# Fewer TensorE tile shapes in the attention maxima, paired and packed maxima jobs, and bias rows made by matmuls

## What was changed

- The halo tile's 64-row maxima jobs are stacked: two heads share a bank, at partitions 0 and 64. Short pieces of several heads are packed side by side in one bank. The last tile's pieces are 512, 461 and 128 keys instead of 512, 333 and 256. There are 17 maxima jobs in each of the eight groups of the causal layer, where there were 24 (first chunk) and 20 (second).
- The mask matmul uses all 128 rows of the identity and of the mask for the halo tile too.
- The single-column matmuls into partition 96 become 97-column matmuls into partitions 0 to 96 (96 leading zero columns in `nmb`), and the transposes likewise write from partition 0 on.
- All eight groups of the causal layer use "row" tokens; before, two did. The window layer keeps four of each.
- Of the nine bias rows ScalarE makes four, GpSimd five, and they are made earlier in the order. Four instead of six jobs of the second group stand in the head, and the value projections are spread over slots 3 to 15 instead of 4 to 20.
- The loads of the side tensors for the third layer also wait for the window layer's bias-row DMAs. The two setup products of the third layer are placed one unit earlier in the order.

```diff
+Job = namedtuple("Job", "parts count width slot step piece")
+Part = namedtuple("Part", "h base rows query col key width cover")
+
+
 def max_slot(h, i):
 
-    return QH * (FULL if i == 0 else (i - 1) % FULL) + h
+    return QH * (FULL if i == 0 else (i - 1) % FULL) + (h if i else h // 2)
+
+
+def max_base(h, i):
+
+    return 0 if i else WINDOW * (h % 2)
+
+
+def causal_pieces(end, rows):
+
+    cuts = [0] + [end - rows - (end - rows) % BANK] * (end - rows >= BANK) + [end]
+    if end > 2 * BANK:
+        cuts = [0, BANK, end - rows, end]
+    return list(zip(cuts, cuts[1:]))
 
 
 def causal_ring_jobs(c):
@@ -88,20 +105,25 @@
     for i in CHUNKS[c]:
         rows = ROWS[i]
         end = S + BEFORE + AT[i] + rows
-        cuts = list(range(0, end, BANK)) + [end]
-        if cuts[-1] - cuts[-2] < rows:
-            cuts[-2] = end - HALF
-        for piece, (c0, c1) in enumerate(zip(cuts, cuts[1:])):
-            mask = (0, c1 - c0 - rows, rows) if c1 == end else None
-            jobs.append((rows, 1, c1 - c0, i, piece, ((AT[i], 0, c0, c1 - c0, mask),)))
-    return jobs
+        pieces = causal_pieces(end, rows)
+        stacked = 1 if i else 2
+        for piece, (c0, c1) in enumerate(pieces):
+            m = c1 - c0
+            mask = lambda at: (0, at + m - rows, rows) if c1 == end else None
+            count = min(QH // stacked, BANK // m)
+            for at in range(0, QH, stacked * count):
+                heads = range(at, at + stacked * count)
+                parts = tuple(Part(h, max_base(h, i), rows, AT[i], m * n, c0, m, mask(m * n))
+                              for n in range(count) for h in heads[stacked * n:stacked * (n + 1)])
+                jobs.append((at + stacked * count, Job(parts, count, m, max_slot(at, i), 1, piece)))
+    return [job for _, job in sorted(jobs, key=lambda one: one[0])]
 
 
 def window_ring_jobs(c):
     w = P + WINDOW
     tiles = [i for i in CHUNKS[c] if i]
-    return [(P, FULL, w, tiles[0], 0,
-             tuple((AT[i] - WINDOW, w * n, S + AT[i] - WINDOW, w, (0, w * n, w)) for n, i in enumerate(tiles)))]
+    return [Job(tuple(Part(h, 0, P, AT[i] - WINDOW, w * n, S + AT[i] - WINDOW, w, (0, w * n, w))
+                      for n, i in enumerate(tiles)), FULL, w, max_slot(h, tiles[0]), QH, 0) for h in range(QH)]
...
-AT_ONCE = ((0, 0), (0, 1))
+AT_ONCE = tuple((g, q) for g in range(2) for q in range(4))
...
     if (g, q) not in (AT_ONCE if jobs_of is causal_ring_jobs else AT_ONCE_NEAR):
         return [("shift", g, q)]
-    tiles = sorted({i for job in jobs_of(g) for i in range(job[3], job[3] + job[1])})
-    return [("row", g, q, i) for i in tiles]
-
-
-FIRST_JOBS = 6
+    return [("row", g, q, i) for i in CHUNKS[g] if i or jobs_of is causal_ring_jobs]
+
+
+FIRST_JOBS = 4
...
                 pool.tensor_copy(v1[:, :, :, DH], keep[:, 0:nblk].unsqueeze(2).broadcast_to([P, nblk, H])).then_inc(v_ready, 1)
+                for blk in range(KEPT_BY_ACT, nblk):
+                    pool.tensor_scalar(kept_row[:, blk], (vrow if blk else vrow0)[:], keep[:, blk:blk + 1], None,
+                                       ALU.mult).then_inc(v_ready, 1)
...
             elif what == "ring":
-                g_, q, h, j = args
+                g_, q, j = args
                 wait_stacked(g_, q)
-                rows = ring_jobs[g_][j][0]
-                for query, c, key, m, cover in ring_jobs[g_][j][5]:
+                for h, base, rows, query, c, key, m, cover in ring_jobs[g_][j].parts:
                     if cover:
                         m0, to, mn = cover
-                        pe.matmul(bk[0:rows, to:to + mn], identb[0:rows, 0:rows], mask[0:rows, m0:m0 + mn], start=True,
-                                  stop=False, skip_group_check=True)
-                    ins = pe.matmul(bk[0:rows, c:c + m], qs[q][0:KR, h, query:query + rows],
+                        pe.matmul(bk[base:base + rows, to:to + mn], identb[:, 0:rows], mask[:, m0:m0 + mn],
+                                  start=True, stop=False, skip_group_check=True)
+                    ins = pe.matmul(bk[base:base + rows, c:c + m], qs[q][0:KR, h, query:query + rows],
                                     ks[q][0:KR, h, key:key + m], start=cover is None, stop=True, skip_group_check=True)
             elif what == "shift":
                 pe.wait_ge(max_ready, shift_at[tuple(args)] + 1)
                 slots = slots_of(args[0])
-                ins = pe.transpose(bk[0:slots, 0:P // 2].bitcast(BF16), nmb[:, args[1] % 2, 0:slots], identb[:])
+                ins = pe.transpose(bk[0:KR + slots, 0:P // 2].bitcast(BF16), nmb[:, args[1] % 2, 0:KR + slots], identb[:])
             elif what == "row":
                 g_, q, i = args
                 if token == rows_of(g_, q)[0]:
                     pe.wait_ge(max_ready, shift_at[g_, q] + 1)
                 for h in range(QH):
-                    slot = max_slot(h, i)
-                    ins = pe.matmul(bk[KR:KR + 1, h * P:h * P + ROWS[i]], nmb[:, q % 2, slot:slot + 1], identb[:, 0:ROWS[i]],
+                    slot, base = max_slot(h, i), max_base(h, i)
+                    ins = pe.matmul(bk[0:KR + 1, h * P:h * P + ROWS[i]], nmb[:, q % 2, slot:slot + KR + 1],
+                                    identb[:, base:base + ROWS[i]],
                                     start=True, stop=True, skip_group_check=True)
...
                 act.wait_ge(rows_loaded, 16 * nrows)
-                for blk in range(nblk):
+                for blk in range(KEPT_BY_ACT):
                     act.activation(kept_row[:, blk], (vrow if blk else vrow0)[:], ACT.Copy, scale=keep[:, blk:blk + 1])\
                        .then_inc(v_ready, 1)
...
                     slot = max_slot(0, i)
-                    act.dma_start(qs[q][KR:KR + 1, :, q0:q0 + ROWS[i]],
-                                  nmT[slot:slot + QH, q % 2, 0:ROWS[i]]).then_inc(shift_loaded[q % 2], 16)
+                    if i:
+                        act.dma_start(qs[q][KR:KR + 1, :, q0:q0 + ROWS[i]],
+                                      nmT[KR + slot:KR + slot + QH, q % 2]).then_inc(shift_loaded[q % 2], 16)
+                    for b in range(0 if i else 2):
+                        act.dma_start(qs[q][KR:KR + 1, b::2, q0:q0 + ROWS[i]],
+                                      nmT[KR + slot:KR + slot + QH // 2, q % 2, WINDOW * b:WINDOW * (b + 1)])                           .then_inc(shift_loaded[q % 2], 16)
                     q0 += ROWS[i]
...
                 dve.memset(nmx[:], UNUSED).then_inc(cleared, 1)
+                dve.memset(nmb[:], 0.0).then_inc(cleared, 1)
                 dve.memset(banks[:, OUT, :], 0.0).then_inc(cleared, 1)
...
             elif what == "ring":
-                g_, q, h, j = args
-                rows, n, wd, i0, piece, _ = ring_jobs[g_][j]
-                slot = max_slot(h, i0)
-                dst = nmx[0:rows, q % 2, slot:slot + QH * (n - 1) + 1:QH, piece]
-                src = bk[0:rows, 0:n * wd].rearrange("p (t n) -> p t n", t=n)
+                g_, q, j = args
+                _, n, wd, slot, step, piece = ring_jobs[g_][j]
+                dst = nmx[:, q % 2, slot:slot + step * (n - 1) + 1:step, piece]
+                src = bk[:, 0:n * wd].rearrange("p (t n) -> p t n", t=n)
                 dve.tensor_reduce(dst, src, AX.X, ALU.max, negate=True).then_inc(ring.done["v"], 1)
-                if h == QH - 1 and j == len(ring_jobs[g_]) - 1:
+                if j == len(ring_jobs[g_]) - 1:
                     dve.wait_ge(*ring.emptied(token))
                     n = shift_at[g_, q]
                     if n >= 2:
                         dve.wait_ge(*ring.filled(turned_by(shifts[n - 2])))
                     slots = slots_of(g_)
-                    dve.tensor_reduce(nmb[:, q % 2, 0:slots], nmx[:, q % 2, 0:slots], AX.X, ALU.min).then_inc(max_ready, 1)
+                    dve.tensor_reduce(nmb[:, q % 2, KR:KR + slots], nmx[:, q % 2, 0:slots], AX.X, ALU.min).then_inc(max_ready, 1)
             elif what == "shift":
                 g_, q = args
                 n = shift_at[g_, q]
                 if n >= 2 and shift_count[shifts[n - 2][1:]]:
                     dve.wait_ge(shift_loaded[q % 2], shift_count[shifts[n - 2][1:]])
                 slots = slots_of(g_)
-                dve.tensor_copy(nmT[0:slots, q % 2, :], bk[0:slots, 0:P // 2].bitcast(BF16)).then_inc(ring.done["v"], 1)
+                dve.tensor_copy(nmT[KR:KR + slots, q % 2, :], bk[KR:KR + slots, 0:P // 2].bitcast(BF16))\
+                   .then_inc(ring.done["v"], 1)
...
-               "written": stack_done,
+               "written": stack_done, "rows_in": [(shift_loaded[tok[2] % 2], shift_count[tok[1:]]) for tok in shifts[-NQ:]],
...
 EARLY_VALS = 6
+KEPT_BY_ACT = 4
...
-    head = first[:-ND] + [t for t in second if t not in flips + norms] + first[-ND:] + norms + begun[:2] + flips + begun[2:]
```

(29 more changed lines are left out.)

## What the kernel has to compute

```python
# layer 0: causal self-attention plus context, then an MLP
q, k, v = heads(ln(x) @ w_qkv + b_qkv); kc, vc = heads(ctx @ w_ckv + b_ckv)
s = q @ cat(k, kc).T * scale;  s = where((j >= t) | (j <= i), s, -inf)
x = x + softmax(s) @ cat(v, vc);  x = x + gelu(ln(ln(x)) @ w1 + b1) @ w2 + b2
# layer 1: linear attention over the context, and window attention (64 back)
lin = phi(q @ Wqf) @ sum(phi(k)^T v) / normalizer
allowed = (j <= i) & (j >= i - 64)
x = x + cat(lin, softmax(where(allowed, q @ kw.T * scale, min)) @ vw) @ Wout
# layer 2: cross-attention, its scores times a given 1024 x 77 weight per head, masked, then a layer norm
x = ln(x + softmax(where(mask, -inf, (q @ k.T * scale) * weights)) @ v @ Wo.T + bo)
# layer 3: cross-attention with heads of 64
x = x + softmax(rms(x) @ wq @ k.T) @ v @ wo
```

## Baseline

| quantity | before |
|---|---|
| time, median of three | 381.76 us (380.4 to 381.78) |
| profiled execution: its time | 382.86 us |
| its span on the slowest core (core 2) | 381.2 us |
| spans of the eight cores | 376.3 to 381.2 us |
| mean granted TensorE clock, by core | 0.985 to 1.000 |
| PE busy | 347.6 us (91%) |
| PEld (weight loads) | 235.3 us (62%) |
| DVE | 250.9 us (66%) |
| ACT | 196.0 us (51%) |
| POOL | 121.6 us (32%) |
| chain that ended last | PE 70%, DVE 13%, ACT 7%, issue 4%, DMA 4% |

### One profiled run, no edit

One profiled execution on the slowest core, in us unless ns is written; L12 is line 12 of the kernel. 1 busy time (PEld: TensorE's weight loads), 2 busy tenths in 40 slices (PEclk: granted clock), 3 DMA queues, 4 the chain that ended last, 5 costly groups with the idle time before them and its releaser, 6 DMA issues.

```text
span 381.2 us, 7550 instructions; the slowest of 8 cores (376.3 to 381.2 us)
## 1 busy us (share of the span) xinstructions
PE 347.6 (91%) x2811; PEld 235.3 (62%) x2811; DVE 250.9 (66%) x601; ACT 196.0 (51%) x340; POOL 121.6 (32%) x192
## 2 busy tenths in 40 slices
PE   5997889989989999889999989989979999989995
PEld 2555434434434444439897765767656778878994
DVE  3666879888988998117575765654127684497841
ACT  1364025636766657787254559635525544344560
POOL 3144001020634161321412375618704201223550
PEclk9998899999999999999999999989999999999999
DMA  7479997860000000000004999871670000000000
GB/s 170 138 126 127 128 128 81 245 213 2 3 0 2 2 0 2 4 0 4 2 0 62 106 107 109 171 232 45 207 275 0 2 1 3 2 0 0 2 29 28
DMA packets 16458, 26.26 MB, mean 69 GB/s; under 512 B 2650, under 2 KB 11802, under 8 KB 15650
## 3 DMA queue, kind: packets, MB, share of 16 engines
q1 hardware_dynamic: 16246, 25.76, 36.2%
q10 hardware_dynamic: 176, 0.02, 0.0%
HBM read 16.49 MB, written 0.53 MB: 45 GB/s over the span
## 4 chain that ended last, share of the span: by engine, by line
PE 70%; DVE 13%; ACT 7%; issue 4%; DMA 4%; POOL 1%; ACTq 0%; POOLq 0%; DVEq 0%
PE banks L800 10%; PE banks L776 8%; PE banks L740 7%; PE banks L245 7%; DVE nmx_causal L1040 5%; PE banks L713 5%; PE banks L1206 4%; PE banks L282 3%; PE banks L730 3%; PE banks L738 3%; PE banks L1870 2%; PE banks L2173 2%; PE banks L825 2%; DMA qs_window<-nmT_window 2%; DMA qs_window<-parts_window 2%
## 5 line engine op out<-in xcount | busy, mean ns | idle before, releaser
L1040 DVE TENSOR_REDUCE nmx_causal<-banks 64x1 f32<-64x512 f32 (+5 forms) x176 | 88.5, 549 | 10.4 <-PE banks L740 8.6
L924 ACT ACTIVATE probs_causal<-banks 128x640 f32<-128x640 f32 (+3 forms) x84 | 64.9, 799 | 37.8 <-PE banks L776 24.0
L740 PE MATMUL banks<-ks_causal,qs_causal 96*64 96x512 bf16 (+5 forms) x176 | 56.6, 337 | 2.5 <-DVE nmx_causal L1040 1.5
L776 PE MATMUL banks<-qs_causal,ks_causal 97*128 97x256 bf16 (+4 forms) x256 | 41.1, 270 | 2.9 <-ACT probs_causal L924 2.9
L800 PE MATMUL banks<-probs_causal,v_causal 128*17 128x256 f32 (+4 forms) x512 | 39.0, 377 | 1.4 <-ACT oT_causal L935 1.2
L647 POOL TENSOR_SCALAR_AFFINE_SELECT probs_causal<-probs_causal 128x512 f32<-128x512 f32 (+3 forms) x24 | 13.3, 554 | 82.6 <-ACT probs_causal L924 82.5
L776 PEld LDWEIGHTS banks<-qs_causal,ks_causal 97*128 97x128 bf16 (+1 forms) x256 | 22.4, 100 | 12.9 <-ACT probs_causal L924 6.1
L740 PEld LDWEIGHTS banks<-ks_causal,qs_causal 96*128 96x128 bf16 (+1 forms) x176 | 17.4, 100 | 20.6 <-DVE nmx_causal L1040 9.8
L647 POOL TENSOR_SCALAR_AFFINE_SELECT probs_window<-probs_window 128x512 f32<-128x512 f32 (+1 forms) x40 | 21.7, 549 | 19.5 <-ACT probs_window L924 17.8
L1040 DVE TENSOR_REDUCE nmx_window<-banks 128x2 f32<-128x384 f32 x32 | 17.3, 557 | 10.5 <-PE banks L740 10.3
L738 PEld LDWEIGHTS banks<-below,identb 128*128 128x128 bf16 (+1 forms) x80 | 7.9, 98 | 20.4 <-DVE nmx_causal L1040 13.9
(11 more groups left out here) (259 smaller groups left out, 724.6 us busy)
## 6 DMA issues: line engine op xcount, KB each, us to landing
ks_causal<-parts_causal SPq DMA_DIRECT2D x24, 137.6 KB
fs_weighted<-in_fside SPq DMA_DIRECT2D x4, 616.0 KB, 7.0
raw_ff<-in_L_xattn_w SPq DMA_DIRECT2D x2, 1024.0 KB, 7.2
qs_causal<-parts_causal SPq DMA_DIRECT2D x24, 72.0 KB
qs_window<-parts_window SPq DMA_DIRECT2D x24, 64.0 KB, 4.6
ks_window<-parts_window SPq DMA_DIRECT2D x12, 99.2 KB
xk_causal<-in_x_keys SPq DMA_DIRECT2D x2, 512.0 KB, 6.3
wk_folded<-in_L_xattn_wk SPq DMA_DIRECT2D x1, 1024.0 KB, 6.2
```

Source lines behind the costliest of these rows:

```text
L740: ins = pe.matmul(bk[0:rows, c:c + m], qs[q][0:KR, h, query:query + rows], ks[q][0:KR, h, key:key + m], start=cover is None, stop=True, sk ...
L776: ins = pe.matmul(banks[0:nk, at + side, o:o + n], ks[q][0:kr, 2 * pair + side, key:key + nk], qs[q][0:kr, 2 * pair + side, q0:q0 + n], st ...
L924: ins = act.activation(dst, src, ACT.Exp, scale=DH ** -0.5)
L1040: dve.tensor_reduce(dst, src, AX.X, ALU.max, negate=True).then_inc(ring.done["v"], 1)
```

## Forecast, written ahead of the run

TensorE and VectorE were taken to bound the kernel together between about 34 and 173 us. Gains of 6 + 0 to 1 + 2 + 1 us, less a part lost to other waits, made about 8 us: 374 us, between 367 and 380.

## Measured

Run time went down by 1.6%.

The kernel took 375.16 us (median of eight executions, 374.41 to 375.94) against 381.43 us for the kernel before (eight, 380.4 to 381.92): 0.984 times as long, interval 0.9823 to 0.9856, 6.3 us less. The profiled execution took 375.23 us and its slowest core, core 4, spans 373.5 us. In some executions of any of these kernels the cores of one die run at a lower clock and the time is some per cent longer; times and ratios here are of the other executions.

The account below looks back on a forecast made before the run.

Parts of the forecast that it names:

- the sign of the prediction: Whole kernel: faster by over 0.5% at 0.80, within 0.5% at 0.11, slower at 0.09.
- Changes of tile shape: TensorE's halo jobs: about 80 changes at 0.11 us each, 24 left after the change, saving 6 us.
- Transposes and one-column matmuls: TensorE, partition 96: transposes and single-column matmuls lose their shape changes too, saving another 3 to 4 us.
- The added row matmuls: TensorE: 14 added groups of four row matmuls eat about 3 us of the 3 to 4 us saved.
- VectorE: 9 to 10 us less: Eight 64x512 reductions go, 5.4 us; packed short ones and the recut last tile save some 4; little counts alone.
- ScalarE's 14 added copies: ScalarE: 14 more copies of about 0.58 us, 8 us in all, mostly in its idle time.
- the strongest case against: Row copies ahead of exponentials hold banks, TensorE waits some 0.8 us for 14, shape changes prove cheap: 385 us; slower 0.09.
- The head: Before the causal layer: five of nine 0.5 us bias-row copies leave ScalarE and the order is shorter, saving 2 us.
- Later side loads: Loading the side tensors later was to save about 1 us.
- the allowance of 1 to 2 us for other waits: Deduction from the summed gains for a part lost where other waits take over, leaving about 8 us.

## Review

### Why the time and the sign of the prediction were right, and which steps were not

The kernel was forecast at 374 us and took 375.16, 6.3 us less than before. The main cause is TensorE's halo work in the causal layer, made in fewer tile shapes and side by side, with row matmuls that keep TensorE from waiting. The wide tile shapes, those of the halo's mask matmuls above all, give 3.6 us: with the narrow shapes put back, and all else as in the new kernel, it took 378.8 us. Of the 2.7 us left, the bias rows and the order of the work ahead of the first exponential give 1 to 2. The other two parts pay only together, and what they save overlaps with the shapes, so that the costs of taking parts out add up to more than the whole. The paired and packed maxima jobs save TensorE and VectorE time: taken out of the new kernel, they cost 8.2 us. The row matmuls in all groups keep ScalarE from standing behind a transpose and its DMA issues: taken out, they cost 7.2 us. Alone on the old kernel, the row matmuls made it 1.0143 times and the pairing 1.0289 times as long, while the new kernel with narrow shapes, which has both, took 0.9954 times the old one's time. Without pairing, the row matmuls add 3.1 us to TensorE's busy time, and the causal layer takes 2.1 us longer even on cores at full clock. Without row matmuls ScalarE gives no exponentials for 5.2 us at a group's end, TensorE stands still for 2.2 us, and its clock falls in the layer on all cores, by core to 0.99 down to 0.93 of full speed on average: on one of them eight value products that take 0.73 us take 1.27 behind such a wait.

- **Changes of tile shape cost about 0.11 us each, 6 us for the halo jobs.** Right in mechanism, and near in size. A halo mask of 64x64 and its product start 0.14 us apart, a mask of 128x64 and its product 0.04 to 0.05, and narrow masks put back cost 0.11 us of busy time for each mask and product. All changes of shape and of jobs together took 4.2 us off TensorE's busy time in the causal layer, where three of the four halo groups' maxima lie: the old kernel with row matmuls alone has 110.6 us there at full clock, the new one 106.4. Some 0.4 us of it belong to the bias rows and the order of the head, with which put back the new kernel has 106.8. Narrow shapes put back lose 2.6 of it and single jobs 3.5; the two losses overlap by 1.9 us, as only wide masks and pairs together let the short pieces of two heads run side by side. That two heads, at partitions 0 and 64, do two 512-column products in 0.34 us, where one took 0.33, the forecast had not seen. The Trainium skill, "TensorEngine Tiling (Array Packing)", Key Properties, says that a change of tiling mode drains the engine while different tiles of one mode run in parallel; the starts 0.14 us apart and the 0.34 us of the two products agree.
- **Transposes and one-column matmuls lose another 3 to 4 us of shape changes.** Wrong, and the largest miss. In the causal layer 68 row matmuls of one column had 5.9 us of busy time and 68 of 97 columns 6.6 (5.1 + 0.8 and 5.5 + 1.1), with like idle time before them.
- **The added row matmuls cost about 3 us.** Right: alone on the old kernel they raised TensorE's busy time in the causal layer from 107.5 to 110.6 us on the cores that kept their full clock. But the forecast had them paid for by the 3 to 4 us above, and they were not.
- **VectorE: 9 to 10 us less.** Its causal reductions fell by 8.0 us (88.5 to 80.5). The forecast gave this little weight by itself; no run tried it apart from TensorE's share. With single jobs in the new kernel VectorE was busy 6.2 us longer in the causal layer, and TensorE stood still 1.2 us longer and was busy 3.5 us longer.
- **ScalarE's 14 added copies lie mostly in idle time, and their wait is the strongest case against.** The queue of ScalarE was the right place to look, with the wrong sign in this kernel: with a transpose and three DMAs it made no exponential for 3.89 us at a group's end, with row copies for 2.95 us. TensorE's waits for exponentials fell from 2.9 to 1.0 us in that layer. The forecast had no term for this. Yet with the row matmuls alone the kernel was slower, by 5.5 us, so that case was real and pairing averted it. Its reason was another than a wait of 0.8 us at each of 14 copies: TensorE waited 1.7 us in all for banks held by row copies, and its 3.1 us of added work and a dip of its clock on five of eight cores (1.6 us) weighed more.
- **The balance in the causal layer.** TensorE's busy time fell by 1.1 us (4.2 less by shapes and pairing, 3.1 more by rows) and its idle time by 1.6: 2.7 us on the core read (115.6 to 112.9), 2.5 by the cores' median.
- **The head: 2 us, by bias rows taken from ScalarE.** The first exponential came 3.2 us sooner, but the reason was mostly another: with bias rows and order put back the first row copy stayed early (49.2 us against 49.5 and, before, 52.0), and with one maxima job for each head and piece it was late again (51.8). The first group's maxima stand ahead of everything, so fewer of them come straight off the time. The bias rows and the order are worth 1 to 2 us.
- **Later side loads: 1 us.** Not seen: the window layer and all behind it took as long as before, 206.7 us from the MLP's first product to the end, both times, by the cores' medians. The wait for the row DMA there, 0.9 us on one core, went, and a wait for the projections' DMA rose from 0.9 to 1.7.

So the total came out near in part by luck, because errors met: 3 to 4 us of shape changes that don't exist and 1 us of side loads on one side; on the other 1.2 us more ahead of the first exponential, 1.6 us less idle time of TensorE, and the allowance of 1 to 2 us for other waits. What stays open is how the halo stack's fourth DMA and the earlier end of the maxima share the fall of the clock with pairing alone, and why some cores keep their clock through the waits after which others lose it.

### What to carry to other kernels

When a change has parts, take each out of the new kernel and put each alone into the old one: here the first read 8.2, 7.2, 3.6 and 2.0 us, which is over three times the whole, and two of the parts alone made the old kernel slower. Look at every core of the trace before you call a longer busy time a cost of instructions: with the row matmuls alone, 1.6 of 4.6 us on one core were a lower clock. A DMA issued from a compute engine's queue costs that engine the wait for its data and 0.6 to 0.9 us for each issue, and what it delays can cost the engine behind it its clock. Keep small TensorE products of one stage in one tile shape, padded with zeros if need be, and put two 64-row jobs at partitions 0 and 64, where both TensorE and the reduction do them in the time of one.

### What the hardware showed that was not expected

A change between a 64x64 and a 96x64 stationary operand costs TensorE about 0.1 us (0.14 from start to start, against 0.04 to 0.05 with 128x64 and 96x64), but going to a single-column stationary operand costs nothing that shows: 218 ns a matmul with one column, 226 with 97. A reduction of 128x512 takes 685 ns against 675 for 64x512. On one core a wait of 2.25 us of TensorE was followed by some 4 us at about half clock, and one of 2.9 us by more than 8 us; on another core of the same execution the same wait of 2.9 us was followed by full clock. With the row matmuls alone, a wait of 1.67 us was followed by a granted clock of 0.70 over 4 us on one core, and one of 1.66 us by 1.00 on another.
